# Third attention's keys computed transposed for two token tiles at once; second token group of the sign network transposed inside the second layer of the first

**Profiler page.** How to read it: one execution, slowest core, us unless ns; L and a number is a source line. 1 busy time by engine, 2 the same in 40 slices (tenths; PEclk the granted TensorE clock), 3 DMA queues, 4 the chain that set the end, 5 groups by cost and what they waited for, 6 DMA issues and landing times. The chain is left out here.

```text
span 3251.5 us, 53455 instructions
## 1 busy us (share of the span) xinstructions
PE 2998.6 (92%) x18640; PEld 2388.0 (73%) x18640; DVE 1956.3 (60%) x3264; ACT 1340.2 (41%) x3568; POOL 1127.4 (35%) x1039
## 2 busy tenths in 40 slices
PE   8999968988867769999999999988999999999978
PEld 6888835555546648888888888767788888888866
DVE  5545389999836556555665656565555455545555
ACT  3222257777744234444444444322333333333333
POOL 0234235555512123333334333344412221222124
PEclk9999979999988979999999999989999999999988
DMA  5333421001020011111111111001111111111101
GB/s 183 98 103 94 145 66 30 22 26 29 13 101 27 1 49 56 43 44 45 43 56 43 49 43 40 17 10 46 43 59 43 57 38 59 48 48 45 36 18 53
DMA packets 171173, 168.20 MB, mean 52 GB/s; under 512 B 10864, under 2 KB 142576, under 8 KB 164512
## 3 DMA queue, kind: packets, MB, share of 16 engines
q1 hardware_dynamic: 170432, 165.80, 16.9%
q10 hardware_dynamic: 608, 0.53, 0.1%
HBM read 127.50 MB, written 38.80 MB: 51 GB/s over the span
## 5 line engine op out<-in xcount | busy, mean ns | idle before, releaser
L912 DVE TENSOR_TENSOR X<-X,at_ps_wo 128x512 f32<-128x512 f32 x128 | 88.0, 688 | 304.0 <-PE at_ps_wo L760 303.9
L671 POOL TENSOR_TENSOR at_prob<-at_prob,at_rc 128x1024 f32<-128x1024 f32 x32 | 61.0, 1905 | 593.4 <-DVE at_rc L926 593.4
L1465 DVE TENSOR_TENSOR at_q_tok<-at_ps_q,at_rr 128x512 f32<-128x512 f32 x128 | 88.2, 689 | 253.2 <-POOL at_rr L1184 253.0
L1352 ACT ACTIVATE at_q_tok<-at_ps_q 128x128 f32<-128x128 f32 x512 | 134.5, 278 | 221.2 <-PE at_ps_q L1228 220.5
L1228 PE MATMUL at_ps_q<-at_wq_hi,at_xt_hi 128*128 128x512 f32 x512 | 214.4, 419 | 10.8 <-DVE at_xt_lo L1505 9.5
L428 PE MATMUL kv_bank<-kv_w_hi,kv_ct_hi 128*128 128x512 f32 x512 | 206.7, 404 | 16.1 <-DVE kv_w_lo L262 16.1
L2685 POOL TENSOR_TENSOR lin_q<-lin_q,lin_qrcp 128x512 f32<-128x512 f32 x128 | 143.9, 1124 | 221.0 <-DVE lin_qrcp L2757 218.6
L1281 PE MATMUL at_ps_wo<-at_wo_hi,at_ot_hi 128*128 128x512 f32 x512 | 211.4, 413 | 6.2 <-DVE X L1461 5.9
L715 PE MATMUL at_ps_q<-at_xt_hi,at_wq_hi 128*128 128x512 f32 x512 | 212.7, 416 | 1.4 <-DVE at_xt_lo L945 1.4
L760 PE MATMUL at_ps_wo<-at_wo_hi,at_ot_hi 128*128 128x512 f32 x512 | 200.6, 392 | 7.5 <-DVE X L912 5.9
L428 PE MATMUL kv_bank<-kv_w_hi,kv_ct_lo 128*128 128x512 f32 x512 | 203.7, 398 | 0.0
(11 more groups left out here) (356 smaller groups left out, 8317.1 us busy)
## 6 DMA issues: line engine op xcount, KB each, us to landing
at_v_raw<-v_scratch SPq DMA_DIRECT2D x256, 128.0 KB, 3.1
v_scratch<-kv_vsb SPq DMA_DIRECT2D x32, 512.0 KB, 3.6
kT_scratch<-kv_kts SPq DMA_DIRECT2D x32, 512.0 KB, 4.1
at_wq_raw<-wq_dram SPq DMA_DIRECT2D x16, 1024.0 KB, 5.2
at_k<-kT_scratch SPq DMA_DIRECT2D x64, 256.0 KB, 2.8
at_wo_raw<-wo_dram SPq DMA_DIRECT2D x16, 1024.0 KB, 5.7
lin_ctx<-ctx_dram SPq DMA_DIRECT2D x30, 256.0 KB, 4.1
X<-wkv_dram SPq DMA_DIRECT2D x6, 1024.0 KB, 10.8
```

The source lines that it names most:

```text
L671: nc.gpsimd.tensor_tensor(half, half, over_keys(rc[:, :]), ALU.mult).then_inc(s["prob"], 1)
L912: nc.vector.tensor_tensor(tile, tile, wo_ps[:, :], ALU.add).then_inc(s["xacc"], 1)
L1352: nc.scalar.activation(q_tok[:, t % 2, h, :], q_ps[t % 2][:, h, :], ACT.Square, accum_out=ssq[:, t % 2, h:h + 1])\
L1465: nc.vector.tensor_tensor(q_tok[:, t % 2, :, :], q_ps[t % 2][:, :, :], rr[:, t % 2, :].unsqueeze(2).to_broadcast([P, GROUP, HD]), ALU.mult)\
```

**Old kernel.**

| what | value |
|---|---|
| median of 3 runs | 3253.36 us (3251.3 to 3255.09) |
| the profiled execution: its own time | 3253.25 us |
| the profiled execution: its span in the trace | 3251.5 us |
| PE busy | 2998.6 us (92%) |
| DVE, ACT, POOL busy | 1956.3, 1340.2, 1127.4 us |
| mean granted TensorE clock over the span | 0.96 |
| context stage: first and last matmul of a product start | 13.7 and 405.4 us |
| next stage: its first loads are issued | 412.4 us |
| sign network: first and last matmul of a layer start | 2137.6 and 2242.5 us |

**Reference program.**

```python
# attention 2: H, KVH, HD = 32, 8, 128
k = (cross_attention_states @ Wk.T).reshape(bsz, kv_len, KVH, HD).transpose(0, 2, 1, 3)
v = (cross_attention_states @ Wv.T).reshape(bsz, kv_len, KVH, HD).transpose(0, 2, 1, 3)
k = _rmsnorm(k, k_norm_w)
...
# attention 3: NKV, HDIM = 8, 128
k_, v_ = jnp.split(kv @ Wkv + bkv, 2, axis=-1)
k = k_.reshape(B, Lk, NKV, HDIM)
v = v_.reshape(B, Lk, NKV, HDIM)
...
# sign network: conn_dense multiplies by +1 or -1 from the bits of k0, k1, k2
h = s0 * conn_dense(k0, x)
h = jax.nn.relu(h) * 2.0
h = ei_dense(h, k1, s1, P)
h = jax.nn.relu(h) * 2.0
return ei_dense(h, k2, s2, P)
```

**Modification.** In the context stage keys 3 are no longer computed as tokens x columns and transposed. In every odd tile, and for it and the tile before together, the weight columns of one head are the stationary operand and the two tiles' 256 tokens the moving one, which gives the keys of a head transposed; two heads share a PSUM bank. DVE adds the bias on the way out, and one transfer stores two tiles. The PE order of an odd tile is keys 3 (four banks), keys 2, values 2, values 3, transposes of keys 2; an even tile has no keys 3. The banks are allotted anew, the weight blocks of keys 3 are loaded last, tile 1 waits for all of the weights, and in the last tile the last load of X is issued after everything else.

```diff
@@ stage_context, PE
+            def keys3(i, free, count):
+                wait(pe, free, count)
+                for half in range(2):
+                    head = 2 * KVW + HD * (2 * i + half)
+                    for k in range(KC):
+                        for j, (b, a) in enumerate(((w_hi, ct_hi), (w_lo, ct_hi), (w_hi, ct_lo))):
+                            mm = nc.tensor.matmul(bank_of("k3", 1, i)[:, 2 * P * half:2 * P * half + 2 * P],
+                                                  b[:, k, head:head + HD], a[:, :, k, :],
+                                                  start=k == 0 and j == 0, stop=k == KC - 1 and j == 2)
+                mm.then_inc(s["mm"], 1)
             def tile(t, u, it):
                 pe.wait_ge(s["ct_lo"], t + 1)
+                if u:
+                    if isinstance(t, int) and t == 1:
+                        pe.wait_ge(s["w_lo"], BLOCKS)
+                    for i in range(2):
+                        keys3(i, "k2", evicted(i))
+                    for i in range(2):
+                        keys3(2 + i, "v2", evicted(i))
                 for i in range(2):
-                    product(t, u, i, "k2", before(i))
+                    product("k2", t, u, i, i, "v3" if u else "v2", evicted(i))
                 for i in range(2):
-                    product(t, u, 2 + i, "v3", before(i))
+                    product("v2", t, u, i, 2 + i, "k3" if u else "v3", evicted(i))
                 for i in range(2):
-                    product(t, u, 4 + i, "k3", before(i))
+                    product("v3", t, u, i, 6 + i, "k3" if u else "k2", evicted(i) + 2 * u)
                 for i in range(2):
-                    transposes(0, i, "k2", now(i), "kt3", before(i))
-                for i in range(2):
-                    product(t, u, 6 + i, "v2", now(i))
-                for i in range(2):
-                    transposes(1, i, "k3", now(i), "kt2", now(i))
+                    transposes(t, i)
@@ stage_context, placement and loads
-        BANK_OF = (0, 1, 2, 3, 4, 5, 2, 3)
+        LOADED = (0, 1, 2, 3, 6, 7, 4, 5)
+        FIRST_BANK = ({"k2": 0, "v2": 2, "v3": 4}, {"k3": 0, "k2": 4, "v2": 0, "v3": 2})
@@ stage_context, SP: stores of a tile
+                sp.wait_ge(s["v2"], t * 2 + 2)
+                sp.dma_start(c.v[2][:, :, t, :], vsb[:, 0, :, :]).then_inc(s["vst2"], 16)
+                if u:
+                    sp.wait_ge(s["k3"], t * 2 + 2)
+                    sp.dma_start(c.kT[3][:, :, bass.ds((t - 1) * P, 2 * P)], kts3[:, :, :]).then_inc(s["kst3"], 16)
+                sp.wait_ge(s["v3"], t * 2 + 2)
+                sp.dma_start(c.v[3][:, :, t, :], vsb[:, 1, :, :]).then_inc(s["vst3"], 16)
+                sp.wait_ge(s["kt2"], t * 2 + 2)
+                sp.dma_start(c.kT[2][:, :, bass.ts(t, P)], kts[:, :, :]).then_inc(s["kst2"], 16)
+                if not later(t):
+                    sp.wait_ge(s["lut_out"], 16)
+                    sp.dma_start(w1, ins["x"][:, 8:12, :]).then_inc(s["x_in"], 16)
@@ stage_context, DVE: keys3_copied is gone; first in an odd tile
+            def keys3_out(t):
+                wait(dve, "kst3", (t - 1) * 8)
+                for i in range(4):
+                    dve.wait_ge(s["mm"], t * 8 - 2 + i + 1)
+                    nc.vector.tensor_tensor(kts3[:, 2 * i:2 * i + 2, :],
...
+                                            ALU.add).then_inc(s["k3"], 1)
@@ stage_context, DVE and ACT ahead of tile 1
+                if i == 6:
+                    split(1, 1)
```

```diff
@@ stage_signed, PE
             layer_pass(0, 0)
-            for u in range(4):
-                transposes(1, u)
             for g in range(GROUPS):
-                layer_pass(1, g)
+                layer_pass(1, g, 1 if g == 0 else None)
@@ stage_signed, DVE
             relus(0, 0, 2)
-            for u in range(4):
-                x_rest(1, u)
-            normed(2)
             for g in range(GROUPS):
-                relus(1, g, g + 3 if g + 3 < GROUPS else None)
+                relus(1, g, rest_of=1 if g == 0 else None)
+                if g == 0:
+                    normed(2)
                 if g + 1 < GROUPS:
-                    relus(0, g + 1)
+                    relus(0, g + 1, 3 if g == 0 else None)
```

More of the change, by code:

```diff
@@ L110, in stage_context @@
                       "w_in3 w_in4 w_in5 w_hi w_lo row_in ct_in0 ct_in1 ct_hi ct_lo mm kss kvar krs k2 k3 v2 v3 "
-                      "tr2 tr3 kt2 kt3 kst2 kst3 vst2 vst3 kqw x_in")
+                      "tr2 kt2 kst2 kst3 vst2 vst3 kqw x_in")
     def wait(eng, name, count):
@@ L128, in stage_context, with bank_of, products @@
         ct_hi, ct_lo = sb("ct_hi", [P, 2, KC, P], F32R), sb("ct_lo", [P, 2, KC, P], F32R)
-        ksb = sb("ksb", [P, 2, KVH, HD])
+        ksb = sb("ksb", [P, KVH, HD])
         kss, kvar, krs = (sb(x, [P, KVH]) for x in ("kss", "kvar", "krs"))
-        kts, vsb = sb("kts", [P, 2, KVH, P]), sb("vsb", [P, 2, KVH, HD])
-        w_raw = [x[:, :, :, :].rearrange("p (a n) h m -> p (a n h m)", a=2).rearrange("p (k m) -> p k m", k=KC)
-                 for x in (kts, vsb)] + [tiles_of_x(i) for i in range(4)]
+        kts, kts3, vsb = sb("kts", [P, KVH, P]), sb("kts3", [P, KVH, 2 * P]), sb("vsb", [P, 2, KVH, HD])
+        w_raw = [kts3[:, :, :].rearrange("p h m -> p (h m)").rearrange("p (k m) -> p k m", k=KC),
+                 vsb[:, :, :, :].rearrange("p (a n) h m -> p (a n h m)", a=2).rearrange("p (k m) -> p k m", k=KC)] \
+            + [tiles_of_x(i) for i in range(4)]
         PLACE = (0, 1, 2, 3, 4, 5, 2, 3)
+        LOADED = (0, 1, 2, 3, 6, 7, 4, 5)
         bank = [ctx.enter_context(nc.psum_tensor(f"kv_bank{i}", [P, 512], F32)) for i in range(6)]
         trp = [ctx.enter_context(nc.psum_tensor(f"kv_tr{i}", [P, 4, P], F32)) for i in range(2)]
-        BANK_OF = (0, 1, 2, 3, 4, 5, 2, 3)
+        FIRST_BANK = ({"k2": 0, "v2": 2, "v3": 4}, {"k3": 0, "k2": 4, "v2": 0, "v3": 2})
+        PRODUCTS = {"k2": 0, "v2": 2, "v3": 4}
         block = ctx.enter_context(nc.Block())
-        four = lambda x, layer, i: x[:, layer, 4 * i:4 * i + 4, :]
+        four = lambda x, i: x[:, 4 * i:4 * i + 4, :]
+        def bank_of(name, u, i):
+            return bank[FIRST_BANK[u][name] + i]
+        def products(name, t, u, i):
+            return t * 8 + 2 * u + PRODUCTS[name] + i + 1
         by_head = lambda x: x[:, :].rearrange("p (h m) -> p h m", h=4)
@@ L163, in _ @@
                     sp.wait_ge(s["w_lo"], PLACE[i] + 1)
-                sp.dma_start(w_raw[PLACE[i]], ins["wkv"][:, :, HALF * i:HALF * i + HALF]).then_inc(s[f"w_in{PLACE[i]}"], 16)
+                sp.dma_start(w_raw[PLACE[i]], ins["wkv"][:, :, HALF * LOADED[i]:HALF * LOADED[i] + HALF]).then_inc(s[f"w_in{PLACE[i]}"], 16)
                 if i == 1:
@@ L183, in tile @@
                         sp.dma_start(tiles_of_x(x), ins["x"][:, 4 * x:4 * x + 4, :]).then_inc(s["x_in"], 16)
[L184 to L192, removed]
+                sp.wait_ge(s["v2"], t * 2 + 2)
[10 more added lines that the diff above has]
+                    sp.dma_start(w1, ins["x"][:, 8:12, :]).then_inc(s["x_in"], 16)
             tile(0, 0, None)
             tiles(sp, tile)
-            for x in ("kst2", "kst3", "vst2", "vst3"):
+            for x in ("kst2", "vst2", "vst3"):
                 sp.wait_ge(s[x], 16 * TILES)
+            sp.wait_ge(s["kst3"], 8 * TILES)
             sp.wait_ge(s["x_in"], 64)
@@ L203, in split @@
                 act.wait_ge(s[f"ct_in{u}"], (t - u) * 8 + 16)
-                wait(act, "mm", (t - 1) * BLOCKS)
+                wait(act, "mm", (t - 1) * 8 if u else t * 8 - 6)
                 nc.scalar.copy(ct_hi[:, u, :, :], ct[:, u, :, :]).then_inc(s["ct_hi"], 1)
@@ L208, in weights_rounded, with squares, values_out @@
                 act.wait_ge(s[f"w_in{PLACE[i]}"], 32 if i >= 6 else 16)
-                nc.scalar.copy(w_hi[:, :, HALF * i:HALF * i + HALF], w_raw[PLACE[i]]).then_inc(s["w_hi"], 1)
-            def squares(t, i):
-                act.wait_ge(s["mm"], t * BLOCKS + i + 1)
+                nc.scalar.copy(w_hi[:, :, HALF * LOADED[i]:HALF * LOADED[i] + HALF], w_raw[PLACE[i]]).then_inc(s["w_hi"], 1)
+            def squares(t, u, i):
+                act.wait_ge(s["mm"], products("k2", t, u, i))
                 for h in range(4):
-                    nc.scalar.activation(ksb[:, 0, 4 * i + h, :], bank[i][:, HD * h:HD * h + HD], ACT.Square,
+                    nc.scalar.activation(ksb[:, 4 * i + h, :], bank_of("k2", u, i)[:, HD * h:HD * h + HD], ACT.Square,
                                          accum_out=kss[:, 4 * i + h:4 * i + h + 1]).then_inc(s["kss"], 1)
-            def values_out(t, i):
-                act.wait_ge(s["mm"], t * BLOCKS + 2 + i + 1)
-                nc.scalar.copy(four(vsb, 0, i), by_head(bank[2 + i])).then_inc(s["v2"], 1)
+            def values_out(t, u, i):
+                act.wait_ge(s["mm"], products("v2", t, u, i))
```

(98 more changed lines are left out.)

**Forecast.** PE was taken to bound the context stage. Terms 12.7 - 2.3 - 2.8 - 2 = 5.6 us, plus 3 for the sign network, summed to 8.6, so 3244.8 us; predicted 3244.5 us, range 3238 to 3251.

**Outcome.** Change in run time: +1.7%.

| | before | after |
|---|---|---|
| median of the runs beside each other | 3252.74 us | 3307.6 us (3304.45 to 3308.66) |
| ratio, 95% interval | | 1.0173 (1.0161 to 1.0185) |
| the profiled execution's own time, its span | 3253.25, 3251.5 us | 3307.82, 3306.1 us |
| context stage: last transposes start | 406.4 us | 399.5 us |
| next stage: its first loads are issued | 412.4 us | 408.9 us |

The kernel became 1.7% slower. Up to the end of the sign network it is 2.1 us ahead; attention 3, of which the diff changes no line, takes 896.9 us from its first to its last score matmul where it took 836.0. That is 60.9 us, more than the whole loss.

A forecast was written before the change was run, and what follows sets the result against it.

The forecast's parts named there:

- 5.6 us for the context stage: Context stage: net saving of 5.6 us, from 12.7 saved less 2.3, 2.8 and 2 us.
- I expect no new waits: Context stage: DVE and POOL have room, busy 101 and 81 of 196 us, so no new waits.
- The rival named for the other side: Context stage: 768 narrow matmuls paced by weight loads, 0.19 us each, adding 54 us, about 3298 us; slower given 0.04.
- Transposes against narrow matmuls: Context stage: 8 of 16 transposes per tile removed save 12.7 us; 768 matmuls of 256 columns add about 2.3.
- The start of tile 1: Context stage: tile 1 waits for the eighth weight block, one DVE split of 2.3 us later; about 2.8 us lost.
- The end of the stage: Context stage: the last load of X moves behind the last transposes, 2 us more of tail.
- The sign network: Layer 1 can start while the second transposes wait; 3 us of PE's 4.71 us idle time counted as saved.

The follow-up runs named there:

- the last run: Kernel after, not moved, with the matmul on the rests of the values left out of attention 3, its loop 64 instructions shorter: 3227.24 us against 3251.18, 0.9926.

**Why the prediction was wrong.**

The forecast was 3244.5 us, faster by 8 us than the 3252.7 of the kernel before; measured were 3307.6, slower by 55.

**The main cause: the code of a loop of another stage is now loaded anew at each branch back.** The diff lengthens PE's program ahead of attention 3 by 238 instructions, which moves that stage's loop of 1,582 instructions by 18 within the blocks of about 256 (16 KB each, by the count above) in which code is loaded, by the reading above across a block's edge. Now each of six branches back waits about 8 us for code and resumes at half clock: attention 3 takes 896.9 us instead of 836.0 between its first and its last score matmul. With the 18 instructions given back as idle waits and all else kept, the kernel took 3242.9 us (0.9983 of before) and loaded code in 96 transfers instead of 150; with the old kernel moved by 238 instructions attention 3 took 896.5 us, the transfers were 150, and the kernel took 1.0242 of before. With the loop shortened by 64 instructions and not moved, the extra loads of code were gone as well. That the place of this loop's code is the cause is shown by these runs. That seven blocks stay loaded and eight do not fits all of them (a loop of 1,582 instructions can lie across either number, one of 1,518 across seven at most), but no run saw the blocks themselves. Of the nine transfers for each branch such a loop accounts for eight; that the ninth is the next block, fetched ahead, as the expectation of the last run has it, was not shown. In the kernel before the same loop, more than six blocks long, turned with no block loaded twice (no instruction transfer from 2420 to 3060 us). Nor was the exact place of the edges seen: by this reading the old loop started within the first 18 instructions of a block, while a count from the program's first instruction puts it 224 into one.

**The step that failed** was the sum's silent one, that a stage which the diff does not touch keeps its time: 5.6 us for the context stage, plus 3 for the sign network, was taken as the change of the whole kernel, and all other stages were put at nothing without a reason. Attention 3 took 60.9 us more. "I expect no new waits" was right for the middle of the stage it was said of, and wrong for the kernel. (The sum itself gave 3244.8; no term stands behind the last 0.3.)

**The rival named for the other side came near the time and missed the reason.** It had the narrow matmuls paced by weight loads at 0.19 us each, 54 us more, 3298 us. They run 0.12 us apart in the new kernel, and the context stage ends earlier. That the time came within 10 us of it is luck, and no sign of its mechanism.

**Transposes against narrow matmuls: right.** 12.7 us saved and 2.3 added were forecast, 10.4 net over eight pairs of tiles. A pair takes 47.0 us instead of 48.5, 1.5 each, 12 in all. (A tile was put at 24.1 us; two sets of transposes before, at 211.75 and 235.99, stand 24.24 apart. With that the narrow matmuls would have added 1.5 us and not 2.3.)

**The start of tile 1: right in kind, too small.** It was put at 2.8 us for waiting for the last block of weights. The tile starts at 38.68, after 4.4 us idle where the kernel before had waited 2.1, so 2.3 us more. PE then runs at half clock until 44.6 (granted clock 0.52 from 38 to 45 us), about 2.9 us more, which the sum did not have. 12 less 2.3 and 2.9 leaves 6.8, and the last transposes come 6.9 us earlier than before. In the kernel with the 18 idle instructions PE idled for 3.6 us there and the clock stayed at 1.00.

**The end of the stage: 2 us forecast, 3.4 measured.** From the last transposes to the next stage's first loads 6.0 us became 9.4, since the load of 1 MB of X now starts behind them, at 401.7, when the rest is done. Of 6.9 us gained on PE 3.5 reach the next stage.

**The sign network: 3 us forecast, 1.0 measured.** PE no longer idles for 4.7 us ahead of the transposes, but layer 1 then waits four times for POOL's rests, 2.8 us together, and once for a rest of DVE, 0.9: 3.7 us of idle time instead of 4.7.

With the loop put back the changed kernel takes 3242.9 us against 3250.3: 7.4 us by the medians, 2 to 9 by the interval, where the sum had 8.6. That is not a check of its terms. As measured in the new kernel they come to 3.5 for the stage and 1.0 for the network, and the kernel with the 18 instructions got more partly because its clock stayed full at tile 1.

**What to carry to other kernels.**

A change's cost is not confined to its stage: here PE's program came in by 16 KB transfers while the kernel ran, and a loop of 1,582 instructions in an untouched stage lost 60.9 us when its code moved. Where a program has a long loop in it, count the instructions that a change adds ahead of each loop. A count from the program's start did not give the place of the block edges here, so it tells how far a loop moves and not across how many blocks it lies. In the trace, look first at the number of instruction transfers (95 became 150) and for waits on "issue" at a loop's first matmul (47.0 us in six); a change there, in a stage the diff leaves alone, is the sign. Idle instructions ahead of the loop can put it back (18 did here), but have to be counted anew after each edit. A loop that fits whatever its start, as one of 1,518 instructions would by the reading above, should not need them. Two kernels are best compared with the loop at the same place.

**What the runs showed of the hardware.**

- With the loop of 1,582 instructions at the wrong place, each branch back cost about 8 us of idle PE (47.0 us in six). The other 13.9 us of the stage's loss, 2.3 for each branch, are my estimate for the half clock after it (512 columns 0.43 us apart instead of 0.23, until about 2420.0 at the first branch).
- A move by 18 instructions made the whole difference: 96 instruction transfers of 16 KB at one place, and 150 and 61.4 us more in attention 3 at the other. By the reading above these are 7 and 8 blocks; a longer loop was not tried.
- Semaphore waits that are already satisfied were not free: 476 of them, two to an instruction, put off PE's first matmul from 13.6 to 27.6 us.
- Matmuls of 256 columns with fresh weights each ran 0.12 us apart also where the moving operand lies in two pieces of 128 (229.73 and 229.85 in the kernel after).
